# The skip term of a state-space layer: a diagonal product on TensorE, or a multiply-add on VectorE in PSUM

## What was changed

`skip` goes, and with it `diagD`, its three products on VectorE and TensorE's wait for them. `sum_after_skip` becomes `time_order`: the same waits, and the four pieces are transposed into YBANK as plain transposes with nothing under them. In `gated_sum` VectorE first runs a scalar_tensor_tensor, bank = h * D + bank, in place in PSUM, waits for it on a semaphore of its own, and then multiplies by the gate as before. For z = 5 `time_order` stands where `sum_after_skip` stood, and the waits of `skip` stand there too. SyncE's three waits on `ysum_mm` become waits on `y_ok`, since VectorE is now the last reader of h.

```diff
-        diagD = sb("diagD", [128, IC, 128])
...
-            sp.wait_ge(ysum_mm, IC)
+            sp.wait_ge(y_ok, IC)
             for e in range(2):
                 load_w2(e)
-            sp.wait_ge(ysum_mm, IC + 1)
+            sp.wait_ge(y_ok, IC + 1)
             load_half(2)
...
-            sp.wait_ge(ysum_mm, G * IC)
+            sp.wait_ge(y_ok, G * IC)
             load_half(17)
...
-            for i in range(IC):
-                dve.tensor_scalar(diagD[:, i, :], ident[:, :], par[:, i, P_D:P_D + 1], None,
-                                  ALU.mult).then_inc(diag_ok, 1)
...
                 dve.wait_ge(ysum_mm, z + 1)
                 dve.wait_ge(gate_ok, g + 1)
+                dve.scalar_tensor_tensor(ps[:, YBANK, :], hid[g][:, i, :], par[:, i, P_D:P_D + 1], ps[:, YBANK, :],
+                                         ALU.mult, ALU.add).then_inc(skip_ok, 1)
+                dve.wait_ge(skip_ok, z + 1)
                 dve.tensor_tensor(sg[:, g, i, :], ps[:, YBANK, :], sg[:, g, i, :], ALU.mult).then_inc(y_ok, 1)
...
-            pe.wait_ge(diag_ok, IC)
             u_transposes(0, 0)
...
-            def skip(z):
-
-                g, i = z // IC, z % IC
+            def time_order(z):
+
                 if z:
                     pe.wait_ge(y_ok, z)
                 else:
                     pe.wait_ge(hidden_ok, 2 * IC + 2)
                 if z == G * IC - 1:
                     pe.wait_ge(x_low_ok, 2)
-                pe.matmul(ps[:, YBANK, :], diagD[:, i, :], hid[g][:, i, :], start=True, stop=True)
-
-            def sum_after_skip(z):
                 pe.wait_ge(yT_ok, z + 1)
                 for q in range(TPG):
-                    last = pe.matmul(ps[:, YBANK, 128 * q:128 * (q + 1)], yT(z)[:, 128 * q:128 * (q + 1)], ident[:, :],
-                                     start=False, stop=True, is_transpose=True, skip_group_check=True)
+                    last = pe.transpose(ps[:, YBANK, 128 * q:128 * (q + 1)], yT(z)[:, 128 * q:128 * (q + 1)], ident[:, :])
                 last.then_inc(ysum_mm, 1)
...
-                    skip(n // SLICES - 1)
-                    sum_after_skip(n // SLICES - 1)
+                    time_order(n // SLICES - 1)
...
             pair_output(1, range(IC - 1))
-            skip(G * IC - 1)
             summed(UNITS - 1)
-            sum_after_skip(G * IC - 1)
+            time_order(G * IC - 1)
```

More of the change, by code:

```diff
@@ L234, in program @@
         negA_ok = sem("negA_ok")
-        diag_ok = sem("diag_ok")
+        skip_ok = sem("skip_ok")
         dt_ok = sem("dt_ok")
```

## The computation

```
hidden, gate = split(x @ in_proj_w.T)                 # 384 channels each
h  = silu(causal_conv4(hidden) + conv_b)
dt = softplus(dt_proj(x_proj_ts(h)) + dt_proj_b)
state[t] = exp(A * dt[t]) * state[t-1] + dt[t] * B[t] * h[t]
y[t] = sum over the 16 states of state[t] * C[t]
y = (y + h * D) * silu(gate)                          # h * D is the skip term; D has one number per channel
out = y @ out_proj_w.T
```

## The kernel as it stood

| | |
|---|---|
| median of 3 runs | 425.6 us (425.19 to 426.79) |
| profiled execution | 425.67 us, span 423.7 us |
| mean granted TensorE clock | 0.936 of full |
| busy: TensorE matmul | 368.8 us (87%) |
| busy: VectorE | 224.3 us (53%) |
| busy: ScalarE | 214.4 us (51%) |
| busy: GpSimd | 211.9 us (50%) |

### One profiled run, no edit

One profiled execution on the slowest core, in us unless ns is written; L12 is line 12 of the kernel. 1 busy time (PEld: TensorE's weight loads), 2 busy tenths in 40 slices (PEclk: granted clock), 3 DMA queues, 4 the chain that ended last, 5 costly groups with the idle time before them and its releaser, 6 DMA issues.

```text
span 423.7 us, 5569 instructions
## 1 busy us (share of the span) xinstructions
PE 368.8 (87%) x1686; PEld 263.3 (62%) x1687; DVE 224.3 (53%) x329; ACT 214.4 (51%) x388; POOL 211.9 (50%) x159
## 2 busy tenths in 40 slices
PE   4789779899985999999999868956899999999980
PEld 4733235455553654667668767845688888888870
DVE  0577849665892775769881618836143223232310
ACT  0044889736797695694455545851233233323320
POOL 2110659974797475789998102750013344334433
PEclk9999959999998899999998967987899999999995
DMA  7940620000023152000299940323113222322221
GB/s 213 307 146 0 293 107 0 3 3 0 2 100 130 70 198 74 2 22 29 89 276 271 254 116 23 120 98 48 36 36 63 47 43 43 58 50 43 31 28 19
DMA packets 28691, 36.95 MB, mean 87 GB/s; under 512 B 6160, under 2 KB 24128, under 8 KB 27648
## 3 DMA queue, kind: packets, MB, share of 16 engines
q1 hardware_dynamic: 18864, 27.38, 21.5%
q0 software_dynamic: 4080, 4.39, 6.8%
q10 hardware_dynamic: 5728, 4.93, 4.1%
HBM read 28.29 MB, written 8.40 MB: 87 GB/s over the span
## 4 chain that ended last, share of the span: by engine, by line
PE 40%; ACT 18%; DMA 18%; issue 9%; DVE 7%; ACTq 5%; POOLq 1%; another core or an unknown queue 1%; SPq 0%; DVEq 0%
DMA out<-ysb,token_r 17%; PE ps L1321 12%; ACT decays L704 6%; PE ps L1338 6%; ACT diagB L692 5%; PE ps L1474 2%; PE ps L1233 2%; PE ps L1231 2%; DVE w L348 2%; ACTq L641 2%; DVE ysb L1142 1%; PE ps L1263 1%; PE ps L1439 1%; PE ps L1242 1%
## 5 line engine op out<-in xcount | busy, mean ns | idle before, releaser
L956 DVE TENSOR_TENSOR_SCAN states<-decays,ps 128x1024 f32<-128x1024 f32 x48 | 109.1, 2282 | 45.4 <-PE ps L1321 35.7
L516 POOL TENSOR_TENSOR states<-states,c_all 128x1024 f32<-128x1024 f32 x48 | 114.3, 2387 | 36.9 <-DVE states L956 36.3
L1321 PE MATMUL ps<-diagB,dt_uT 128*128 128x512 f32 x192 | 95.2, 621 | 1.5 <-ACT dt_uT L682 1.0
L594 POOL DMA_INDIRECT out<-ysb,token_r x23 | 36.1, 1571 | 67.4 <-DVE ysb L1142 50.4
L704 ACT ACTIVATE decays<-dt_uT,negA 128x504 f32<-128x504 f32 x96 | 60.3, 704 | 18.4 <-DVE states L956 18.4
L1338 PEld LDWEIGHTS ps<-ident,states 128*128 128x128 f32 x384 | 46.5, 145 | 23.0 <-issue 22.8
L1321 PEld LDWEIGHTS ps<-diagB,dt_uT 128*128 128x128 f32 x192 | 34.3, 198 | 32.7 <-issue 28.2
L1130 DVE TENSOR_TENSOR hm<-ps,sa 128x512 f32<-128x512 f32 x31 | 21.4, 690 | 60.1 <-PE ps L1445 56.3
L1474 PE MATMUL ps<-w,hT 128*128 (+1 forms) x248 | 46.8, 334 | 5.3 <-ACT hT L809 5.3
L1338 PE MATMUL ps<-ident,states 128*128 128x128 f32 x384 | 51.3, 278 | 0.0
L805 ACT ACTIVATE sa<-ps 128x512 f32<-128x512 f32 x31 | 18.6, 598 | 63.3 <-PE ps L1445 61.4
(11 more groups left out here) (174 smaller groups left out, 516.5 us busy)
## 6 DMA issues: line engine op xcount, KB each, us to landing
c_all<-c_scratch SPq DMA_DIRECT2D x8, 1024.0 KB, 4.8
w_raw<-in_w13T SPq DMA_DIRECT2D x9, 512.0 KB, 9.6
w_raw<-in_w13T SPq DMA_DIRECT2D x18, 256.0 KB, 9.0
w<-in_w2T SPq DMA_DIRECT2D x9, 384.0 KB, 9.1
xs<-rows_scratch SPq DMA_DIRECT2D x23, 128.0 KB, 2.4
rows_scratch<-dt_uT ACTq DMA_DIRECT2D x5, 520.0 KB, 8.6
c_all<-in_xT SPq DMA_DIRECT2D x4, 256.0 KB, 7.0
c_all<-in_xT SPq DMA_DIRECT2D x1, 1024.0 KB, 12.9
```

The source lines that it names most:

```text
L516: pool.tensor_tensor(states[:, n % SLOTS, :], states[:, n % SLOTS, :], c_all[:, s, :], ALU.mult).then_inc(cs_ok, 1)
L594: pool.indirect_dma_start(out=out_d, out_offset=bass.IndirectOffsetOnAxis(ap=token_r[:, r:r + 1], axis=0), in_=ysb[:, r, :], in_offset=Non ...
L956: dve.tensor_tensor_scan(states[:, n % SLOTS, :], decays[:, n // PAIRS % DBUF, n % PAIRS, :, :, :].rearrange("p q n s -> p (q n s)"), unit ...
L1321: last = pe.matmul(unit_banks(n)[:, q, :], uT[:, g, i, 128 * t:128 * (t + 1)], diagB[:, s, q, :, :].rearrange("p n t -> p (n t)"), start=T ...
```

## Expected

TensorE's unbroken stream bounds the scan's second half, 159 to 220 us; removing skip products there and in the tail, less VectorE's tail delay, gives 0.9 + 0.4 + 0.86 + 0.86 - 0.4 = 2.62 us: 423.0, range 421.8 to 425.4.

## Measured

The kernel now needs 1.1% less time.

The kernel after takes 421.72 us (median of 6 runs, 420.48 to 423.03) against 426.2 for the kernel before (median of 6, 425.19 to 427.13): ratio 0.9894, 95% interval 0.9864 to 0.9924. That is 4.5 us less, 3.2 to 5.8. The forecast was 423.0 with a range of 421.8 to 425.4: the direction is right, the gain is larger than forecast and just outside the range. That it came so close is in part luck: two terms that the forecast did not have, a loss of 1.4 to 1.7 us and a gain of 2.5, partly cancel.

A forecast was written before the change was run, and what follows sets the result against it.

The forecast's parts named there:

- Products 2, 3 and 4: Skip products in the scan's second half, in TensorE's unbroken stream: removing them gives 0.9, 0.4 and 0.86 us.
- Number 3: Skip product in the scan: 0.4 us goes, then the transposes wait for ScalarE's copy, by about zero to 0.1.
- Number 5: Skip product in the tail behind the scan: 0.86 us goes, so the last sums start that much earlier.
- the added instruction: VectorE before each gating product: 0.69 plus 0.09 wait, free in the scan, 0.4 us late in the tail.
- Rival (d): The added VectorE instruction takes 1.48: 0.8 us more in the tail, 0.5 at number 4, 424.4; chance 0.09.
- (b): GpSimd sets the pace in the scan, so the leads of numbers 3 and 4 are lost: 424.3; chance 0.09.
- the Sum: Whole kernel: 0.9 + 0.4 + 0.86 + 0.86 - 0.4 = 2.62 us less, from 425.67 to 423.05.
- the same distance from it to the end: Behind the first scatter: scatter comes 2.6 us earlier and the time from there to the end stays unchanged.
- Rival (c): TensorE's clock falls in the tail as well as at number 0, 4.7 us for both: slower, 427.75; chance 0.07.
- numbers 0 and 1: Skip products ahead of a wait for ScalarE: removing them gives nothing, the stands grow to 1.65 and 2.11 us.
- rival (a): TensorE's clock falls behind number 0's longer stand, costing 2.35 us; hidden at number 1; 425.4, chance 0.15.
- Moved loads: SyncE's loads that wait for the gated product instead of the transposes: later issue costs nothing.

The follow-up runs named there:

- e9: Kernel before, skip still on TensorE, with the first half's eight small logits products spread between other TensorE work instead of in one run; ratio to before 0.9936.
- e12: Kernel before, all six skip products on TensorE, two thirds of four first-half output products left out; not timed, trace read only up to the residual sum.
- e1: Skip term on VectorE for numbers 0 and 1 only, product left on TensorE for 2 to 5; ratio to the kernel before 1.0011.
- e10: Kernel after with the first half's small logits products spread between other TensorE work instead of in one run; ratio to the kernel before 0.9898.
- e7: Kernel after with the old diagonal product kept on TensorE as overwritten filler at numbers 0 and 1; ratio to the kernel before 0.9898.
- e15: Kernel after with five unused 128x512 products put where TensorE stands 5.33 us behind the scan; 416.01 us, ratio to the kernel before 0.9786.
- e3: Skip term on VectorE for number 5 only, in the tail, the other products left on TensorE; ratio to the kernel before 0.998.
- e4: Kernel before with only SyncE's three waits moved from the transposes to the gated product; ratio to the kernel before 0.9998.

## Afterwards

### Why the prediction was right and wrong, point by point

**The terms in the scan held.** Products 2, 3 and 4 were to give 0.9, 0.4 and 0.86, 2.16 in all; the stretch from step 28 to 47 shrank by 2.10 in each of the six kernels that take these three off TensorE's stream (59.53 to 59.56 against 61.64 and 61.65), and number 4 alone gave 0.85. Number 3 met ScalarE, which was "late next": its transposes wait 0.33 us for the copy, where zero to 0.1 had been forecast.

**Number 5 and the added instruction, nearly.** Forecast 0.86 - 0.4 = 0.46; where the tail has no spell, the sum comes 14.27 to 14.31 us behind the last step with number 5 on TensorE and 13.90 to 14.02 with it on VectorE: 0.3. The instruction at 0.75 there and its wait make the stand of TensorE 0.23 at 231.53, inside what the term allowed. (Before's trace had a nearer row for the price: its fifteen rows of the same VectorE instruction between 27 and 44 us, on SBUF, take 0.75 each.) Rival (d) falls. GpSimd didn't set the pace (b): the scan's gain arrives whole.

**The step that failed: the Sum.** It counted the rows of the tail with the price they had in one execution and let the scan's 2.16 pass through unchanged ("the same distance from it to the end"). It did not ask at what clock that tail ran. Before has 0.61 between 225 and 229 us, just ahead of the earlier trace rows; with 2 us taken out of the scan the logits came at another moment, and the spell did not come. That the run of logits brings the spell is shown by e9, and that the product itself doesn't by e12; why it does so at one moment and not at the other stays open. Over the traces, with number 5 on TensorE, the sum is 16.76 us behind the last step with the spell (15.98 to 17.53, four traces) and 14.29 without (three): 2.5 us, close to the 2.7 (1.7 to 3.8) that e9 gained without the change. I had read the clock in the stretches where I feared a loss and not where the kernel before already had one. Rival (c) names the right place and the wrong direction.

**The terms "nothing" for numbers 0 and 1.** At number 0 wrong by rival (a), to which I gave 0.15: the clock fell behind the longer stand in all four traces that have it, at 1.74 us by step 16 and 1.4 on average by step 28, instead of the 2.35 I had priced. At number 1 the term holds: behind the stand of 2.20 us the clock fell in two of the four traces (e1 and e10) and not in the other two, where the four matmuls behind it take 1.88 as usual (at 129.57 in the kernel after). Where it fell it cost nothing, since TensorE then stands for ScalarE anyway, 2.66 us in e1 instead of 4.36 in the kernel after, and steps 12 to 28 take 60.37 and 60.53 us with it and 60.51 and 60.50 without; rival (a) had said that a spell would be hidden there. e1:

```profile
128.78 0.66 PE L1367 MATMUL ps<-ident,xnT 128*128 128x128 f32 x4 [2.20 <-ACT xnT L718]
129.25 3.58 PE L1328 MATMUL ps<-diagB,dt_uT 128*128 128x512 f32 x4
...
136.36 1.08 PE L1285 MATMUL ps<-ident,u 128*128 128x128 f32 x4 [2.66 <-ACT dt_uT L685]
```

The Trainium skill, TensorE: Matmul & The Clock Gate, Part 1, says of the clock that "the default state is throttled, and activity releases the throttle". At number 0, in the tail and at 243 us the traces agree with it (0.83, 0.84 and 0.51 behind a stand or thin products, 1.00 where e7 and e15 put work there and e9 put dense products between the thin ones), though the kernel after has the thin products in one run and 1.00; I had set the rule aside for one row at 16 us.

**The terms together.** With the means over the traces 1.4 - 2.10 - 0.3 - 2.5 = -3.5 us, within the measured gain of 3.2 to 5.8 and 1 us short of its middle; where that 1 us lies stays open. The two profiled executions differ by less, 2.64: +0.14 to step 12, +0.63 to 28, -2.09 to 47, -1.98 to the sum, +0.66 behind it. That last stretch varies from 184.2 to 188.6 us among kernels that don't differ there (all but e15); e3 and e9 have the short ones, with other spells behind 240 us. The distance from the first scatter to the end, which the prediction took as fixed, is 161.9 us before and 162.5 after, and 159.7 to 162.5 over these traces. What decides that in one execution is open, and it may be why single traces and medians differ by a microsecond or two here.

**Moved loads** cost nothing, as forecast (e4).

### What to carry to other kernels

Read the granted clock over the whole chain before summing terms: a stretch at the lower level is a term, and an edit that shifts work by 2 us can add one or take one away that is as large as the edit. Here taking work off TensorE paid only where it runs without a break; at number 0 the removed product had been holding the clock up ahead of a stand (1.4 to 1.7 us lost). And a stand of TensorE that can't be shortened can be filled: here five products with no use, 4.46 us of work, gave about as much again as the whole change.

### What the runs showed of the hardware that I had not expected

- At before's moment, eight products of eight columns each in one run (16 matmul instructions, 2.5 us, in which TensorE reads busy for 2.58 of 2.60 us) brought a fall of the clock from 1.00 to 0.50 in all six traces that have them there, 1.9 to 3.4 us behind the first of them; the same eight with dense products between them did not (e9). In five other traces, where the run came 1 to 3 us sooner behind the spell before it, it brought none.
- One spell of TensorE's clock reaches far: with the clock held in 243 to 257 us, TensorE's work there shrank from 12.74 to 9.63 us with more matmul instructions in it (51 against 42), and the first scatter, which is VectorE's and GpSimd's work, came 2.9 us earlier.
- VectorE's three-operand instruction with PSUM as input and output took 0.73 to 0.75 us on 128x512 in the kernel after, against 0.69 for the gating product. Chained behind it by a wait, the gating starts without a pause: at 230.00 + 0.75 = 230.75 it ends, at 230.78 the next starts. The Trainium skill, VectorE: DVE Perf Modes, section The DRAIN you can't avoid, would have put a flush of its duration less 266 ns, here an estimated 0.48 us, between them; the trace differs, and the measurement decides.
